# A transformer block on one core: another order of the first loads and scores, and the second batch's fourth-head keys on VectorE

## The diff under test

The tokens of the first two batches are loaded ahead of the condition. One warm-up product less is run, and the memset of one row of `hg` moves from VectorE's start to its unit 0. The key projection of batch 1 moves behind the fourth-head scores of batch 0. The fourth-head keys of batch 1 are made by VectorE, between the second and third maxima of batch 0, and no longer by ScalarE. `turn_maxima(0)` comes before `scores_q(1)`, and `add_maxima(0)` before the first maxima of batch 1.

```diff
--- before.py
+++ after.py
@@ -254,8 +254,8 @@
                 sp.dma_start(bl[f][:, :, :], bass.AP(tensor=src.tensor, offset=src.offset,
                              ap=[[0, P], [1, B * 2 * LEFT]])).then_inc(bl_in[f], 16)
 
+            x_load(0)
             sp.dma_start(cs[:, :, :], cond).then_inc(cond_in, 16)
-            x_load(0)
             sp.dma_start(wm[:, C_K:C_Q], w_main[:, C_K:C_Q]).then_inc(wk_in, 16)
             sp.wait_ge(wf_zero, 1)
             sp.dma_start(wf[0:2 * LEFT, :], w_few).then_inc(wf_in, 16)
@@ -549,20 +549,17 @@
                 act.wait_ge(pv_done, b + 1)
                 nc.scalar.activation(ot[:, b % 2, :], bank(4)[:, 0:2 * N], ACT.Copy).then_inc(ot_copied, 1)
 
-            def both_copy(p, t, src, keys):
+            def both_copy(p, t, src):
 
                 for i in range(2):
                     half = slice(2 * TILE * i, 2 * TILE * (i + 1))
                     mm = nc.scalar.activation(qt[half, p, 1, t], src[0:2 * TILE], ACT.Copy)
-                    if keys:
-                        mm = nc.scalar.activation(k4[half, p, t], src[2 * TILE:4 * TILE], ACT.Copy,
-                                                  scale=few[2 * TILE:4 * TILE, 2 + PACK + i:3 + PACK + i])
                 return mm
 
             def keys_copy(g):
                 act.wait_ge(b_done, g)
                 if g == 1:
-                    both_copy(g % RING, slice(0, GT), bank(5)[:, 0:GT], False).then_inc(both_copied, 1)
+                    both_copy(g % RING, slice(0, GT), bank(5)[:, 0:GT]).then_inc(both_copied, 1)
                 else:
                     nc.scalar.activation(kt[:, g % RING, :, :].rearrange("p h t -> p (h t)"), bank(5), ACT.Copy)\
                         .then_inc(k_copied, 1)
@@ -583,7 +580,7 @@
                 act.wait_ge(q0_done, b + 1)
                 nc.scalar.activation(qt[:, 0, 0, tok(b)], queries, ACT.Copy).then_inc(q0_copied, 1)
                 act.wait_ge(b0_done, b + 1)
-                both_copy(0, tok(b), both, b == 1).then_inc(both0_copied, 1)
+                both_copy(0, tok(b), both).then_inc(both0_copied, 1)
 
             def gelu(g, c):
                 m = HCH[c][1]
@@ -672,7 +669,6 @@
             nc.vector.memset(hlf[:, :], 0.0).then_inc(hlf_zero, 1)
             dve.wait_ge(hlf_zero, 1)
             nc.vector.memset(hlf[0:2 * LEFT, :], 1.0).then_inc(hlf_zero, 1)
-            nc.vector.memset(hg[96:97, :, NCH - 1, :], 1.0).then_inc(set_by_dve, 1)
 
             dve.wait_ge(silu_exp, 1)
             nc.vector.tensor_scalar(cr[:, :, :], ce[:, :, :], 1.0, None, ALU.add).then_inc(silu_step, 1)
@@ -732,8 +728,8 @@
                 nc.vector.tensor_tensor(km[:, 0, :, tok(b)], keys[:, None, 0:N].to_broadcast([P, PACK, N]),
                                         few[:, 2:2 + PACK, None].to_broadcast([P, PACK, N]), ALU.mult).then_inc(km0_ready, 1)
 
-            def keys_first(n, t, src):
-                dve.wait_ge((b0_done, b_done)[n], 1)
+            def keys_first(n, t, src, b=0):
+                dve.wait_ge((b0_done, b_done)[n], b + 1)
                 for i in range(2):
                     half = slice(2 * TILE * i, 2 * TILE * (i + 1))
                     ins = nc.vector.tensor_scalar(k4[half, n, t], src[2 * TILE:4 * TILE],
@@ -802,9 +798,14 @@
                 nc.vector.tensor_copy(hl[:, G % RING, :], part.bitcast(BF16)).then_inc(hl_ready, 1)
 
             dve.wait_ge(ones_set, 6)
-            row_maxima(0, (None, lambda: mask_first(1, bank(5))))
+            def second_keys():
+                mask_first(1, bank(5))
+                keys_first(0, tok(1), bank(6)[:, 0:N], 1)
+
+            row_maxima(0, (None, second_keys))
             statistics(2)
-            row_maxima(1, (lambda: add_maxima(0), None))
+            add_maxima(0)
+            row_maxima(1)
             dve.wait_ge(k_done, 1)
             nc.vector.tensor_tensor(km[:, 1, :, :], bank(4)[:, None, 0:GT].to_broadcast([P, PACK, GT]),
                                     few[:, 2:2 + PACK, None].to_broadcast([P, PACK, GT]), ALU.mult).then_inc(km1_ready, 1)
@@ -852,6 +853,8 @@
                 if turn_group(u) is not None and u < B - 3:
 
                     left_over()
+                if u == 0:
+                    nc.vector.memset(hg[96:97, :, NCH - 1, :], 1.0).then_inc(set_by_dve, 1)
                 if u == 2:
                     statistics(5)
             dve.wait_ge(gates_in[2], 16)
@@ -904,7 +907,7 @@
                 return mm
 
             pe.wait_ge(warm_set, 1)
-            keep_warm(10)
+            keep_warm(9)
             pe.wait_ge(silu_ready, 3)
             pe.wait_ge(wa_in[0], 16)
             for q in range(2):
@@ -1034,8 +1037,6 @@
             first_chunk(0, 1, C_B, bank(6)[:, 0:N], b0_done)
 
             def fourth_of_first():
-
-                first_chunk(1, 2, C_K, bank(5)[:, 0:N], k0_done)
                 pe.wait_ge(both0_copied, 1)
                 pe.wait_ge(fourth_keys, 1)
 
@@ -1045,6 +1046,7 @@
             pe.wait_ge(ht_ready, GB)
             pe.wait_ge(hlf_ready, GB)
             scores_q(0, fourth_of_first)
+            first_chunk(1, 2, C_K, bank(5)[:, 0:N], k0_done)
             first_chunk(1, 2, C_Q, bank(7)[:, 0:N], q0_done)
             first_chunk(1, 2, C_B, bank(6)[:, 0:N], b0_done)
             pe.wait_ge(xn_ready, 2)
@@ -1061,9 +1063,10 @@
             pe.wait_ge(km0_ready, 2)
             pe.wait_ge(q0_copied, 2)
             pe.wait_ge(both0_copied, 2)
-            scores_q(1)
+            pe.wait_ge(fourth_keys, 2)
             pe.wait_ge(max_ready, 3)
             turn_maxima(0)
+            scores_q(1)
             pe.wait_ge(qa_ready, 1)
             pe.wait_ge(ht_ready, 2 * GB)
             pe.wait_ge(hlf_ready, 2 * GB)
@@ -1078,7 +1081,6 @@
             pe.wait_ge(ex_ready, 1)
             turn_maxima(1)
             first_chunk(2, 4, C_Q, bank(6)[:, 0:GT], q_done)
-            pe.wait_ge(set_by_dve, 1)
             pe.wait_ge(ones_set, 6)
             pe.wait_ge(ex_ready, 2)
             turn(2, bank(1)[:, 0:GT], bank(1)[0:LROWS, GT:GT + GT // 2].bitcast(BF16))
@@ -1095,7 +1097,7 @@
                         if b // GB == 1:
                             pe.wait_ge(km1_ready, 1)
                             pe.wait_ge(both_copied, 1)
-                            pe.wait_ge(fourth_keys, 2)
+                            pe.wait_ge(fourth_keys, 3)
                         else:
                             pe.wait_ge(km_ready, b // GB - 1)
                     elif k_group(u - 1) is not None:
```

## The program it belongs to

```python
ada = silu(cond) @ w_ada + b_ada
shift_a, scale_a, gate_a, shift_f, scale_f, gate_f = split(ada, 6)
x = x + gate_a * attn(ln(x) * (1 + scale_a) + shift_a)     # 16 heads of 9
h = ln(x) * (1 + scale_f) + shift_f
x = x + gate_f * (gelu(h @ w_fc1 + b_fc1) @ w_fc2 + b_fc2)
```

## Baseline

| what | value |
|---|---|
| time, median of 3 runs | 153.64 us (153.52 to 153.87) |
| time of the profiled execution | 153.5 us |
| its span | 151.4 us |
| PE busy | 145.8 us (96%) |
| DVE busy | 96.6 us (64%) |
| ACT busy | 88.3 us (58%) |
| POOL busy | 85.8 us (57%) |
| chain of waits, by engine | PE 90%, POOL 3%, ACT 2%, DVE 2%, issue 1% |

### Its profile

The page is one execution under the profiler, slowest core; times in us unless marked ns, Lnnn a source line. Parts: engine busy times, 40 slices in busy tenths (PEclk is TensorE's granted clock), DMA queues, the critical chain, the costliest instruction groups (busy, mean ns, idle before and its releaser), DMA issues.

```text
span 151.4 us, 4962 instructions
## 1 busy us (share of the span) xinstructions
PE 145.8 (96%) x1942; PEld 117.2 (77%) x1942; DVE 96.6 (64%) x276; ACT 88.3 (58%) x209; POOL 85.8 (57%) x243
## 2 busy tenths in 40 slices
PE   7999799999999999999999999999999999999992
PEld 2666688778878887788887878877788988988882
DVE  6778788768868889888887986854352553111102
ACT  3157677676697468459557656758843562462250
POOL 7536850945786881872863856477659777412110
PEclk9999999999999999999999999999999999999999
DMA  4995252152130158100100000000001011110111
GB/s 100 217 243 161 76 157 76 24 164 82 27 80 17 29 140 174 29 7 0 31 2 13 19 4 0 6 0 4 0 0 41 4 39 39 43 41 0 39 39 39
DMA packets 12008, 8.35 MB, mean 55 GB/s; under 512 B 1145, under 2 KB 11186, under 8 KB 11986
## 3 DMA queue, kind: packets, MB, share of 16 engines
q1 hardware_dynamic: 11810, 7.86, 19.7%
q10 hardware_dynamic: 176, 0.18, 0.6%
HBM read 6.23 MB, written 1.20 MB: 49 GB/s over the span
## 4 chain that ended last, share of the span: by engine, by line
PE 90%; POOL 3%; ACT 2%; DVE 2%; issue 1%; POOLq 0%
PE upper L1263 13%; PE lower L953 10%; PE upper L962 9%; PE upper L939 8%; PE upper L929 6%; PE lower L1014 6%; PE upper L1014 6%; PE upper L896 3%; PE upper L969 3%; PE lower L990 3%; PE upper L1006 2%; PE upper L946 2%; PE lower L979 2%; PE lower L921 2%; PE lower L903 2%; PE upper L1007 2%
## 5 line engine op out<-in xcount | busy, mean ns | idle before, releaser
L545 ACT ACTIVATE ex<-lower 128x1024 f32<-128x1024 f32 x32 | 31.0, 1021 | 25.0 <-PE lower L953 25.0
L754 DVE TENSOR_REDUCE nm<-upper 128x4 f32<-128x512 f32 x30 | 19.4, 686 | 7.0 <-PE upper L946 7.0
L1263 PE MATMUL upper<-w,hg 128*128 128x144 f32 (+2 forms) x160 | 21.3, 286 | 0.0
L1263 PEld LDWEIGHTS upper<-w,hg 128*128 128x128 f32 (+2 forms) x160 | 20.2, 190 | 0.6
L399 POOL TENSOR_TENSOR km<-kt,few 128x768 f32<-128x768 f32 x6 | 8.8, 1469 | 17.0 <-ACT kt L567 17.0
L760 DVE TENSOR_REDUCE nm<-upper 128x8 f32<-128x1024 f32 x15 | 18.2, 1215 | 0.0
L594 ACT ACTIVATE hg<-lower 128x256 f32<-128x256 f32 (+1 forms) x21 | 7.9, 382 | 16.9 <-PE lower L1015 16.7
L962 PE MATMUL upper<-ex,vp 128*32 128x128 f32 x512 | 17.3, 276 | 0.0
L953 PE MATMUL lower<-qa,km 32*128 32x128 f32 x384 | 14.5, 278 | 0.8 <-DVE qa L768 0.8
L864 DVE TENSOR_TENSOR fr<-upper,gates 128x144 f32<-128x144 f32 x16 | 4.7, 306 | 16.3 <-PE upper L1263 16.2
L962 PEld LDWEIGHTS upper<-ex,vp 128*32 128x32 f32 x512 | 13.0, 109 | 2.1 <-issue 0.3
(11 more groups left out here) (163 smaller groups left out, 342.1 us busy)
## 6 DMA issues: line engine op xcount, KB each, us to landing
gates<-gate_d SPq DMA_DIRECT2D x1, 1152.0 KB, 7.6
out_x<-yo SPq DMA_DIRECT2D x7, 144.0 KB, 1.9
gates<-gate_d SPq DMA_DIRECT2D x1, 864.0 KB, 6.5
xs<-in_x SPq DMA_DIRECT2D x4, 144.0 KB, 4.1
xs<-in_x SPq DMA_DIRECT2D x2, 288.0 KB, 4.1
bl<-left_d SPq DMA_DIRECT2D x2, 256.0 KB, 3.4
qt<-kt SPq DMA_DIRECT2D x6, 64.0 KB
k<-kt SPq DMA_DIRECT2D x24, 9.0 KB
```

The source lines that it names most:

```text
L545: nc.scalar.activation(ex[:, b % 2, 2 * i:2 * i + 2, :], lower[:, 2 * i:2 * i + 2, :], ACT.Exp, scale=SCALE).then_inc(ex_ready, 1)
L754: nc.vector.tensor_reduce(nm[:, r, TILE * j + MROW:TILE * j + MROW + 4], src[:, j, :].rearrange("p (h m) -> p h m", h=4), AX.X, ALU.max, n ...
L1263: mm = nc.tensor.matmul(bank(6 + b)[:, 0:D], hg[0:n, g % 2, c, b * N:(b + 1) * N], w2[0:n, c, :], start=(c == 0), stop=(c == NCH - 1))
```

## A guess before measuring

TensorE was taken to bound the kernel, with 90% of the chain of waits. Lead-in +0.2 and scores −0.5 summed to −0.3 us, with up to 0.1 more from ScalarE's freed copies: 153.25 us, range 152.6 to 153.9.

## Measured

Change in run time: +0.81%.

The changed kernel is slower. The ratio of its times to those of before is 1.0081, with a 95% interval of 1.0063 to 1.0099. Its median over 21 executions is 155.31 us (153.97 to 156.76), that of before 153.59 us. The median lies higher than the ratio says, because the comparison leaves out eight executions at 156.3 to 156.8 us as slow. Before, one execution of 21 lies above 154.1 us.

A forecast was written before the change was run, and what follows sets the result against it.

The forecast's parts named there:

- the small load waits behind the large one: Lead-in, one load queue: the condition, issued behind the tokens, lands at 3.5 to 4.1 us in place of 2.4.
- VectorE's addition of 1 would shrink: Lead-in on VectorE: the addition, from 3.09 to 3.83 us beside GpSimd's memset, takes about 0.15 us when run later.
- the product would start about 0.2 us later: Lead-in on TensorE: the modulation's product starts 0 to 0.5 us later, likeliest 0.2.
- The token statistics: Lead-in: they began at 4.65 us, wait behind the same VectorE steps as the condition's work, and come out about even.
- The lead-in's term of +0.2 us: Lead-in: the later start of the modulation's product on TensorE adds 0.2 us to the kernel's time.
- TensorE would cool: Gap before the modulation's product: with the condition at 4.1 us or later and masking held up, about 154.1 us.
- The scores' gain of 0.5 us: First scores: maxima turned before the second scores, whose 1.1 us fill the 0.83 us wait for qa; 0.35 us idle remains.
- What was feared of the moved memset: Unit 0: the memset of hg, beside GpSimd's masking of keys, holds that up; part of the way to about 154.1 us.

## Afterwards

### Why the prediction was wrong

The main cause of the loss is TensorE's clock. The tokens were put ahead of the condition, so the condition came late, TensorE idled 1.08 us ahead of the modulation's product (that of silu(cond) and `w_ada`), and then its granted clock was 0.53 from 7 to 10 us. The prediction was 0.3 to 0.4 us faster; the kernel came out 0.81% slower, about 1.2 us.

- **That the small load waits behind the large one held, a little beyond its size.** The condition was to land at 3.5 to 4.1 us in place of 2.4; it landed at 4.18, past 4.1 us, from where on the prediction saw a loss. The Trainium skill, page "DMA: Bandwidth & Descriptors", section "Queues, rings and completion order", says that each DMA engine takes the descriptors of a ring in order; the trace agrees in that 10 KB behind 144 KB landed 2.9 us after issue, ahead of them 1.7.
- **That VectorE's addition of 1 would shrink held.** It took 0.18 us in place of 0.74, once it ran after GpSimd's memset and not beside it.
- **That the product would start about 0.2 us later held.** It started at 5.56 us in place of 5.33. The token statistics, which were to come out about even, began at 4.94 us in place of 4.65.
- **The lead-in's term of +0.2 us is the step that failed.** It counted the delay of the modulation's product to the product's start alone, as though all later work kept its length. The product ended 0.49 us late, and the stretch from there to the first scores took 4.02 us in place of 2.81, so that the first scores came 1.70 us late. That TensorE would cool, that is, that its clock would fall in the gap, was named, but only as the way to a loss, together with a condition at 4.1 us or later and a delay by the memset of `hg`, and at 154.1 us in all. With the gap filled by three more warm-up products the kernel took 154.2 us, and its first scores came 0.75 us earlier although its product began 0.74 later. With the two loads exchanged and nothing else the kernel took 155.2 us once and 156.9 three times, in place of 153.4; in the first of these TensorE idled 0.88 us and its granted clock was then 0.50. With three warm-up products fewer and no late input the ratio of the time to that of before was 1.0125 (1.0084 to 1.0166). The sizes are an estimate: four executions of the changed kernel with a mean granted clock of 1.00 took 154.0 us, nine with 0.989 took 155.2, and before took 153.6, so the late condition would cost about 0.4 us and the fall 1.2 more. No trace of the four was kept. The Trainium skill, page "TensorE: Matmul & The Clock Gate", section "What's actually happening", says "the default state is throttled, and activity releases the throttle"; the trace agrees, with 0.43 us for a product of 512 columns after the gap and 0.21 without it.
- **The scores' gain of 0.5 us failed too: none was measured.** With the new order of scores and maxima and the keys on VectorE, and the lead-in as before, the ratio was 1.0004 (0.9988 to 1.0021). The maxima were to have 0.6 us in hand for the second batch's keys, and their last part was to stay where it was and leave 0.35 us of idle time before the turn. In that kernel they began 0.52 us earlier after the first scores' start (1.57 us in place of 2.09), but their last part ended 0.37 us later (5.35 in place of 4.98), and TensorE idled 0.8 us for it, as long as it had idled for qa. VectorE had become the engine that sets the pace there, and the 0.73 us of keys went into its chain. With the same order and the keys left on ScalarE, the later work came 0.5 us earlier after the first scores in the trace, which is the size that was forecast for the order; the ratio, 0.9984 (0.9957 to 1.0011), doesn't yet show a gain in time.
- **What was feared of the moved memset didn't come.** The memset of `hg` ran at 28.87 us, beside GpSimd's masking in unit 0 (from 28.12 us), and the masking took 1.47 us as before.

What stays open: whether nine warm-up products are enough when the condition comes first. With the load order put back in the changed kernel the ratio was 1.0015 (0.9969 to 1.0061), too wide to say, and in its profiled execution (155.9 us) the modulation's product took 2.35 us in place of 1.42 with no gap ahead of it. So the gap isn't the only way to a slow lead-in. What the eight executions of the changed kernel at 156.3 to 156.8 us did is open too, as no trace of them was kept.

### What to carry to other kernels

Before an early load is moved, look at what TensorE does while it waits: here 1.08 us of idle time was followed by three microseconds at about half the clock, and by the estimate above that cost more than the wait. Filler products have to reach to the start of the real work also when the clock rises under them: then ten of them took 3.72 us in place of 4.29. When work is moved to another engine, follow the chain of the engine that receives it: here 0.7 us of keys on VectorE undid the 0.5 us that a better order of TensorE's work gained in the trace.

### What the runs showed of the hardware that was not expected

- The granted clock is shown as 1.00 in stretches whose products ran at the lower level. With three warm-up products fewer it reads 1.00 up to 16 us, while the product with `w_ada` took 2.44 us in place of 1.45; and before the change the first ten warm-up products took 0.43 us each at a shown 1.00. The length of a known product is the surer sign.
- The moment at which the clock rises differs between profiled executions of nearly the same lead-in: ten warm-up products took 4.29 us before and 3.72 us with only the loads exchanged, though nothing ahead of them differed on TensorE.
- The tokens, issued first, landed at about 3.1 us (0.72 + 2.4), but the 10 KB of the condition, issued 0.5 us later, only at 4.18: a small load behind a large one lands well after it, not just behind it.
